# State-space layer: the rotation and the first column of the decays, all on VectorE

### What does this kernel compute?

```python
Bm = rmsnorm((x @ WB.T).reshape(B_, L, H, N), Bn_w) + B_bias      # N = 128
Cm = rmsnorm((x @ WC.T).reshape(B_, L, H, N), Cn_w) + C_bias
theta_cumsum = jnp.cumsum(theta * dt[..., None], axis=1)
Bm = rope(Bm, theta_cumsum)       # x0*c - x1*s, x0*s + x1*c
Cm = rope(Cm, theta_cumsum)
...
h = at * h + bt * outer(B_prev, x_prev) + gt * outer(Bt, xt)      # per token and head
yt = einsum('bhn,bhnp->bhp', Ct, h)
```

### What does the change do?

VectorE now makes everything of the rotation and the gamma column. The two differences of the second head become one instruction over 64x1024 instead of two over 64x512, so `rot_p` counts five a step and not six. GpSimd keeps only the gating of the outputs at the end of the stage. In VectorE's iteration `starts` stands right before `later_starts`, and `rotate_rest` right behind `rotate`, ahead of the first `add_squares`.

```diff
-            pe.wait_ge(s["rot_p"], k * 6 + 7)
+            pe.wait_ge(s["rot_p"], k * 5 + 6)
...
+        def starts(dve, k):
+            if k:
+                dve.wait_ge(s["dec_done"], k)
+            for blk in range(NT):
+                width = P + 1 - blk
+                last = nc.vector.tensor_tensor(
+                    start[:, :, T * blk:T * blk + width],
+                    diag[:, 0:width].unsqueeze(1).broadcast_to([P, 4, width]),
+                    gamma_tok[:, blk, 4 * k:4 * k + 4].unsqueeze(2).broadcast_to([P, 4, width]), ALU.mult)
+            last.then_inc(s["gamma_in"], 1)
+
+        def rotate_rest(dve, k):
+            for g in range(2):
+                dve.wait_ge(s["rot_p"], k * 5 + 1 + 2 * g)
+                for part, angle in enumerate((sn, cs)):
+                    j = 2 * g + part
+                    last = nc.vector.tensor_tensor(pq[:, part, :], nbc[:, j, :], angle[:, k % 2, :], ALU.mult)
+                last.then_inc(s["prod_p"], 1)
+                dve.wait_ge(s["prod_p"], k * 2 + 3 + g)
+                for h in range(2):
+                    nc.vector.tensor_tensor(rot[64:128, k % 3, h, g, :], pq[64 * h:64 * h + 64, 0, :],
+                                            pq[64 * h:64 * h + 64, 1, :], ALU.add).then_inc(s["rot_p"], 1)
+            half = pr[64:128].rearrange("p (g q) t -> p g q t", q=2)
+            nc.vector.tensor_tensor(rot[0:64, k % 3, 1], half[:, :, 0, :], half[:, :, 1, :], ALU.subtract
+                                    ).then_inc(s["rot_p"], 1)
...
                 if 0 <= k < STEPS:
+                    starts(dve, k)
                     later_starts(dve, k)
                 if k + 2 < STEPS:
                     angles(dve, k + 2)
                 if front:
                     rotate(dve, k + 1)
+                    rotate_rest(dve, k + 1)
                 if k + 2 < STEPS:
                     add_squares(dve, k + 2, 0)
...
-        def rotate_pool(pool, k):
...
-                    last = nc.gpsimd.tensor_tensor(pq[:, part, :], nbc[:, j, :], angle[:, k % 2, :], ALU.mult)
...
-            starts(pool, 0)
-            rotate_pool(pool, 0)
-            for k in range(1, STEPS):
-                rotate_pool(pool, k)
-                starts(pool, k)
-
             pool.wait_ge(s["y_kept"], 4 * output.EARLY + 1)
             output.gate(pool)
```

More of the change, by code:

```diff
@@ L754, in rotate @@
         def rotate(dve, k):
-            dve.wait_ge(s["rot_p"], k * 6 + 1)
+            dve.wait_ge(s["rot_p"], k * 5 + 1)
             dve.wait_ge(s["trig"], k * 2 + 3)
@@ L802, in _ @@
         def _(dve):
-            for n, v in (("n_b", 2), ("n_c", 2), ("prod_v", 2), ("red_done", 1)):
+            for n, v in (("n_b", 2), ("n_c", 2), ("prod_v", 2), ("red_done", 1), ("rot_p", 1), ("prod_p", 2)):
                 dve.sem_inc(s[n], v)
```

### What does the profiler show before the change?

How to read it: one execution, slowest core, us unless ns; L and a number is a source line. 1 busy time by engine, 2 the same in 40 slices (tenths; PEclk the granted TensorE clock), 3 DMA queues, 4 the chain that set the end, 5 groups by cost and what they waited for, 6 DMA issues and landing times. The chain is left out here.

```text
span 1169.2 us, 12932 instructions; the slowest of 8 cores (1156.9 to 1169.2 us)
## 1 busy us (share of the span) xinstructions
PE 891.0 (76%) x4538; PEld 725.1 (62%) x4538; DVE 785.5 (67%) x1187; ACT 534.5 (46%) x896; POOL 514.1 (44%) x358
## 2 busy tenths in 40 slices
PE   5666676666676667576978668999999999985986
PEld 3445455455555555455747447888788888873865
DVE  1799988889989989862624676667676584422332
ACT  3664545455554445511422754454464452432752
POOL 0489777777777777762202132232322322200260
PEclk8877877778878868667988988989999897975898
DMA  6412334422222220004000231011010000001300
GB/s 178 156 43 100 111 100 152 124 81 81 81 82 81 81 82 27 27 27 167 1 1 1 108 109 73 1 73 37 1 37 1 1 1 1 1 1 40 113 1 10
DMA packets 19264, 69.90 MB, mean 60 GB/s; under 512 B 4032, under 2 KB 10496, under 8 KB 15616
## 3 DMA queue, kind: packets, MB, share of 16 engines
q1 hardware_dynamic: 19200, 69.07, 17.8%
HBM read 68.64 MB, written 0.43 MB: 59 GB/s over the span
## 5 line engine op out<-in xcount | busy, mean ns | idle before, releaser
L2176 POOL TENSOR_TENSOR k_kqp<-k_kqp,k_e 128x256 f32<-128x256 f32 x112 | 82.3, 755 | 272.2 <-PE bank L1755 272.2
L552 PE MATMUL bank<-sq,halves 128*128 128x512 f32 x64 | 55.3, 968 | 129.7 <-DVE sq L751 129.6
L538 PE MATMUL bank<-x_t,w_step 128*128 128x256 f32 x512 | 121.1, 392 | 4.3 <-DVE nbc L745 4.3
L888 POOL TENSOR_TENSOR rot<-pr 64x512 f32<-64x512 f32 x32 | 114.4, 3574 | 5.0 <-DVE pr L764 2.8
L538 PEld LDWEIGHTS bank<-x_t,w_step 128*128 128x128 f32 x512 | 98.4, 197 | 18.1 <-DVE nbc L745 5.1
L883 POOL TENSOR_TENSOR rot<-pool_products 64x512 f32<-64x512 f32 x64 | 105.1, 1642 | 5.0
L552 PEld LDWEIGHTS bank<-sq,halves 128*128 128x128 f32 x64 | 16.1, 305 | 137.7 <-issue 137.7
L878 POOL TENSOR_TENSOR pool_products<-nbc,sn 128x512 f32<-128x512 f32 x32 | 46.6, 1458 | 109.2 <-ACT nbc L655 88.9
L643 ACT ACTIVATE rms<-bank,ssm_eps 128x512 f32<-128x512 f32 x32 | 22.0, 687 | 140.6 <-PE bank L552 140.6
L1755 PE MATMUL bank<-k_kqp,k_kq 128*128 128x128 f32 x448 | 67.9, 298 | 23.9 <-DVE k_kq L2073 15.6
L1755 PEld LDWEIGHTS bank<-k_kqp,k_kq 128*128 128x128 f32 x448 | 62.4, 208 | 36.4 <-DVE k_kq L2073 18.5
(11 more groups left out here) (314 smaller groups left out, 2339.1 us busy)
## 6 DMA issues: line engine op xcount, KB each, us to landing
w_step<-in_ssm_step SPq DMA_DIRECT2D x16, 1280.0 KB, 9.2
alphas<-ssm_alpha_rows SPq DMA_DIRECT2D x16, 768.0 KB, 4.8
kda_qkv<-in_kda_qkv SPq DMA_DIRECT2D x8, 768.0 KB, 4.5
dts<-ssm_dt_rows SPq DMA_DIRECT2D x32, 128.0 KB, 7.9
kda_fg<-in_kda_fg SPq DMA_DIRECT2D x9, 256.0 KB, 5.3
arena<-in_xm_q SPq DMA_DIRECT2D x2, 1024.0 KB, 9.0
arena<-in_xm_o SPq DMA_DIRECT2D x1, 2048.0 KB, 12.9
had_in<-in_had_in SPq DMA_DIRECT2D x1, 2048.0 KB, 10.1
```

What stands on the lines that cost most here:

```text
L538: last = nc.tensor.matmul(c.bank[:, 2 * g + half, T * b:T * (b + 1)], w_step[k % 2][:, b, j, 1 + 2 * g + half, :], c.x_t[:, j, :], start=j ...
L552: nc.tensor.matmul(c.bank[:, 4 + g, :], halves[:], sq[:, 2 * g, :], start=True, stop=True).then_inc(s[("ssq_b", "ssq_c")[g]], 1)
L888: nc.gpsimd.tensor_tensor(rot[0:64, k % 3, 1, g, :], pr[64:128, 2 * g, :], pr[64:128, 2 * g + 1, :], ALU.subtract).then_inc(s["rot_p"], 1)
L2176: last = nc.gpsimd.tensor_tensor(right, right, factor.broadcast_to([P, g, m]), ALU.mult)
```

### How long did it take before?

| | us |
|---|---|
| time, median of 3 | 1170.19 (1168.17 to 1170.27) |
| span of the profiled execution | 1169.2 |
| VectorE busy, whole span | 785.5 (67%) |
| GpSimd busy, whole span | 514.1 (44%) |
| TensorE matmul busy, whole span | 891.0 (76%) |
| ScalarE busy, whole span | 534.5 (46%) |
| GpSimd, difference from `pr` (L888), 100 to 470 us | 98.5, 24 of 4.1 |
| GpSimd, sums from `pq` (L883), 100 to 470 us | 76.2, 48 of 1.6 |
| VectorE, subtraction over 64x1024 (L771), 100 to 470 us | 22.2, 12 of 1.85 |
| VectorE, second and third reduction pass (L733, L738), 100 to 470 us | 12 of 1.44, 12 of 1.15 |
| VectorE, decay scan (L792), 100 to 470 us | 40.1, 12 of 3.34 |

### What was predicted before the run?

VectorE was taken to bound the state-space stage, slowed by GpSimd; 10.1 us a step removed against 8.0 less 0.5 added, net 2.6, and 15 x 2.7 = 41 us gave 1129 us, 8 times in 10 between 1110 and 1152.

### Faster or slower?

New time over old: 0.966, so faster.

The changed kernel takes 1129.47 us, the median of 4 runs (1128.82 to 1131.69), against 1169.7 us before (4 runs). The ratio is 0.966, 95% interval 0.9646 to 0.9674. The profiled execution is 1129.9 us long on its slowest core, before 1169.2.

The account below looks back on a forecast made before the run.

Parts of the forecast that it names:

- VectorE bounds the stage: State-space stage, 100 to 470 us: VectorE busy 28.1 us plus 2.6 waiting for scores fills the 30.8 us step.
- The slow products are slow by GpSimd: Products of two SBUF tiles on VectorE: 1717 ns against 666 for a like sum, because GpSimd slows VectorE.
- The rival: Products slow by themselves: eight at 1.73 us, 5.7 us a step over before, about 1255 us; slower by over 0.2%: 0.06.
- What is taken off VectorE: Per state-space step, old VectorE work running at the free speed: 10.1 us removed.
- the products: Four products a step on VectorE fall from 1.73 to 0.67 us each, 4.2 us removed.
- the scans: Two angle scans a step on VectorE fall from 2.7 to an estimated 1.3 us, 1.4 removed.
- the reduction passes: Three reduction passes a step on VectorE fall from 4.3 to about 2.1 us, 2.2 removed.
- the copies: Beta copies a step on VectorE fall from 3.1 to 1.35 us, 1.8 removed.
- the subtraction: The subtraction on VectorE in each step: 0.5 us removed.
- What is added: New VectorE work a step: products 2.7, sums 2.7, subtraction 1.3, decays' first column 1.3; 8.0 us, less 0.5 overlap.
- The wait for the scores may grow: VectorE's waits for the scores and for the norms in a step may grow by some tenths.
- Fifteen steps: Sixteen rotations, the last gaining nothing, give 15 x 2.7 = 41 us; later layers untouched.

### Why was the prediction right, and where its terms were off?

**The main cause is shown.** In the kernel before, GpSimd's elementwise work slowed VectorE, which bounds the stage, by 11.1 us in a step of 30.4 us (10.4 on average over twelve steps); doing the same work on VectorE costs 8.1 us. With GpSimd's instructions of the old kernel cut to one column, all their signals kept, the step fell from 30.4 us to 20.0 at a granted clock of 0.81 and to 19.25 at 1.00, and the kernel from 1166.3 to 1001.7 us; with the changed kernel and the old load put back on GpSimd as idle work, the step rose from 27.4 to 39.0 us and the kernel to 1309.6 us. Twelve instructions of GpSimd a step took about 0.9 us each from VectorE (11.1 / 12), while VectorE, undisturbed, does such a pass of 512 columns in about 0.6 to 0.7.

**VectorE bounds the stage: right.** It was said from busy 28.1 us and 2.6 us of wait for the scores in a step of 30.8. With the idle load put back VectorE was busy for 11.65 us more a step and the step grew by 11.65; with the gamma column alone back on GpSimd both grew by 0.2 to 0.3. In the kernel with GpSimd cut to one column the step followed VectorE fully only at a granted clock of 1.00; at 0.81, with TensorE busy for 19.34 of 20.01 us, 0.75 us of it went into longer waits for the scores.

**The slow products are slow by GpSimd: right.** The prediction argued it from a sum of the same shape at 666 ns, and from the beta copies, which were short in the last step. The sum was a weaker witness than it looked: it was also 0.68 us long at 293.03 us, while an instruction of GpSimd stood in the trace from 292.1 to 298.68. The beta copy was the better one, 3.4 us for two with GpSimd at work and 1.35 once it had no rotation. The rival (slow since they read two tiles and write a third) is ruled out by 674 ns for the same product after the change, where it had been 1717, and by 1.75 us again with the idle load back.

**What is taken off VectorE: 10.1 us a step forecast, 11.1 measured in a step of 30.4 us, 10.4 on average over twelve.** In the step of 30.4 us the products (4.2 forecast, 4.2 measured) and the scans (1.4 and 1.4) were right; the reduction passes gave 2.5 for 2.2, because the third runs in 0.43 us and had been put at the rate of the others; the copies 2.0 for 1.8 and the subtraction 1.0 for 0.5, both sized from means over all steps, in some of which GpSimd had disturbed them for part of the time or not at all (the subtraction took 1.2 us in some and 2.2 in others).

**What is added: 7.5 us forecast after an overlap of 0.5 was taken off, 8.1 measured.** The sums that depend on the products start only when those have ended (75.54 us behind a product that ended at 75.51), so this chain overlaps little. Net, with like waits for the scores, 3.0 us a step. The forecast had 2.6 in one place and multiplied 2.7 in the other; 15 steps of 2.6 would have been 39 us.

**The wait for the scores may grow: wrong in direction.** It fell from 2.6 to 1.5 us a step (31.1 and 18.4 us in twelve). The windows view of the kernel before, for three of its steps, gives length, busy times and then the granted clock:

```profile
263.25:293.63 30.38, 18.58 (x84) 14.83 (x84) 28.71 (x26) 15.20 (x26) 23.39 (x13) 0.84 0.24 78
...
324.07:355.50 31.43, 20.51 (x84) 16.23 (x84) 28.10 (x26) 15.20 (x26) 23.39 (x13) 0.77 0.23 76
...
416.27:448.04 31.77, 23.83 (x84) 18.85 (x84) 26.94 (x26) 15.32 (x26) 23.08 (x13) 0.71 0.24 75
```

and of the changed kernel, where each of the thirteen steps took 27.35 or 27.36 us at a granted clock of 0.81:

```profile
136.32:163.68 27.36, 18.08 (x84) 14.51 (x84) 25.43 (x36) 14.98 (x26) 0.00 (x0) 0.81 0.41 125
```

Of twelve steps before (109 to 478 us), six ran at 0.71 to 0.78 and took 31.0 to 31.8 us, five at 0.84 took 30.4 us, and one at 0.85 took 29.4; the mean is 30.77. In a slow one the granted clock was still 0.67 and 0.76 between 240 and 246 us, where the scores are made, and VectorE waited 2.22 and 0.98 us; at the same place of the next step it was 1.00, the higher of the two levels, 2.4 GHz, and the waits were 1.22 and 0.31, as in the steps after. So some 0.4 us of the gain of 3.4 us a step (30.77 less 30.38) went with steps of a lower clock. This holds beyond the profiled core: before, each of the eight cores had steps of over 31.3 us among its steps of 30.4 to 30.7; after, nearly all steps of all cores took 27.4. Why they vanished was not tested; it is read from the traces of one execution each.

**Fifteen steps: right in number, wrong in what they are.** From the first decay scan to the fourteenth, the changed kernel gained 45.2 us in 13 steps (400.8 to 355.6). It gained only 0.6 us in the last two, and lost 4.0 us before the first scan. The loss was not foreseen. In the first two rotations the copies and scans of VectorE already ran free in the kernel before (1.36 and 1.27 us for two), since GpSimd was idle at that time, so the added work had less to be set against: +2.9 us each, with 1.8 us back from an earlier start of the core that is profiled. In the first of them the reduction passes did get shorter, but VectorE only waited longer behind them, 4.21 us instead of 1.24, for ScalarE's part of the norm, whose sums of squares now came later. The forecast had allowed this wait some tenths more a step; in the steady steps it stayed at nothing. At the end of the layer the gain was 42.0 us (538.53 to 496.51), and the later layers, whose code is the same, took 2.7 us longer on the core profiled here than on the one profiled before. The forecast of 15 x 2.7 = 41 us for 40.2 measured thus had a too small gain per step, a missing loss at the start and two last steps that gained almost nothing, which cancelled: that the sum came out within 1 us is luck.

**On the mechanism.** The Trainium skill, SBUF — State Buffer, section "Who interferes with whom", states that VectorE shares its second read and write port with GpSimd: a VectorE instruction with two SBUF inputs contends with a GpSimd instruction that reads SBUF, one with a single SBUF input outside the two-port modes does not, and the one that comes second is blocked until the first has ended. The traces agree on who is hit: products, beta copies, angle scans and the first two reduction passes, with two SBUF inputs each, went from 1.4 to 1.8 us down to about 0.7, and the norm, with an input in PSUM, stayed at 744 ns. GpSimd was idle during most of the norms; the clearer witness is the product that makes the angles, also with an input in PSUM: it took 0.67 us at 280.92, with GpSimd at work from 280.51 to 283.72, and 0.67 after the change. The third reduction pass has one input and was hit too, 1147 against 426 ns; by the same section a `tensor_scalar` can enter a two-port mode and then contends. That the second waits only for the first is not what every trace here shows: with GpSimd's instructions cut to one column, one of them lasted through four instructions of VectorE in a row, 5.61 us, and the measurement decides.

### What carries over to other kernels?

An engine that is not the bottleneck can still be what makes the bottleneck slow: compare the duration of one instruction with the other engine busy and idle before judging by busy shares. Here an elementwise pass given to GpSimd took about 0.9 us from VectorE, more than the pass itself takes there (0.6 to 0.7), so splitting the rotation between them, with VectorE as the bound and its inputs in SBUF, was a loss; the gamma column alone, put back on GpSimd, was as good as even (+0.24 us a step). When a change is summed per step, do the first and last steps by themselves: they lack the neighbours that the steady step has.

### What did the runs show that was not expected?

Not every VectorE instruction with two SBUF inputs is the one that waits. In the kernel before, the sum of squares and the decay scan keep their length (0.68 and 3.34 us) and GpSimd's instruction stretches instead, to 6.6 us where a like one takes 1.6. In the kernel with GpSimd cut to one column, GpSimd's timeline shows it best:

```profile
202.74 0.51 POOL L888 TENSOR_TENSOR rot<-pr 64x1 f32<-64x1 f32 x1
203.94 5.61 POOL L888 TENSOR_TENSOR rot<-pr 64x1 f32<-64x1 f32 x1 [0.69 <-DVE pr L764]
```

A difference over a single column lies from 203.94 to 209.55 us, just as long as VectorE's subtraction, sum, decay scan and second sum, which end at 209.51. The slowed products of the kernel before instead alternate with GpSimd's instructions, one every 1.67 us. Why four products in a row let GpSimd in between and this sequence does not was not tested.
